# Graph network on one core: four moment buffers and spread kernel products in the spline passes, with edits at the ends of other stages

## The chip, the cores and the metric

The kernel runs as one program on one NeuronCore of a Trainium2 chip; the other cores take no part. The metric is the device time of one launch in microseconds (us), as the median of several executions. TensorE (PE in the profile, with PEld for its weight loads), VectorE (DVE), ScalarE (ACT), GpSimd (POOL) and SyncE (SP) run their own instruction streams and meet on semaphores. SP, ACT and POOL also start DMAs.

## The reference

A graph of 12500 nodes with 32 features and 212500 edges, sorted by destination, goes through four residual networks, each followed by a layer norm. Cut to what is computed:

```python
x = layernorm(x + gin(x))      # 2 x (segment_sum(h[src], dst) + h -> two linear layers)
x = layernorm(x + gcn(x))      # relu, then 2 x segment_sum(x[src] * norm, dst)
x = layernorm(x + spline(x))   # 3 spline convolutions with batch norm
x = layernorm(x + gat(x))      # attention over src, four heads, mean

def sconv(x, src, dst, basis, wi, W, R, b):       # one spline convolution
    z = einsum('nc,kco->nko', x, W)               # 64 kernels of 32 x 32
    msg = sum(basis[:, s, None] * z[src, wi[:, s]] for s in range(8))
    agg = segment_sum(msg, dst) / max(count, 1)
    return agg + x @ R + b
```

`basis` and `wi` come from three attributes of each edge. All arithmetic is float32.

## The kernel before, in words

**Tiles, halves, turns.** The edges lie in 1664 tiles of 128. Sixteen tiles make a *half*, four halves a *turn*: a pass over all edges is 104 halves. Rows of source nodes are fetched from a table in HBM by POOL, one indirect DMA for each tile (L740), into a ring of four buffers of a half each. SP loads the indices of a half (L586) once the ring's buffer is free. In a spline pass it first waits, in the same queue, until DVE has made the last basis product of the half before the last, to load the next basis (L597).

**Stages.** Two passes of the first network (`gin1`, `gin2`), two of the second (`gcn1`, `gcn2`), three spline passes (`sp1` to `sp3`) and the attention (`collect` and `apply`). Between two passes lie a node phase, norms, the store of a new table (`store_table`, L548, after one `table_ready`) and a `turn` that brings the node features to the layout that the sums start from.

**A spline pass (`moments`).** Each tile's gathered rows, weighed with four basis values (`weight_rows`, L1567), are multiplied on TensorE with the other sixteen basis values spread over twelve nearby nodes (`one_hot_basis`, L1778): one float32 matmul of 128x128 by 128x192 for each tile (L933) into one of four PSUM banks. DVE adds the result at the tile's place into a *moment buffer* in SBUF (`add_moments`, L1789; 128 rows, 16 kernel groups, 144 nodes). When a half is done, its moments are multiplied with the sixteen kernel groups on TensorE (`times_kernels`, L919) into one aggregate, which DVE adds to the accumulator (`add_aggregate`, L1797), and ACT clears the buffer (L1248). There are two moment buffers. The products of half k-1 are issued while half k runs, in four bursts of four behind tiles 5, 7, 9 and 11; the aggregate is added after tile 14. The order on each engine is written out by hand. TensorE issues tile t once DVE has added tile t-4.

**The first edge pass (`gin1`).** 13 turns of eight steps. In each step TensorE builds eight count matrices, ACT evicts them from PSUM (L1211) and stores them in HBM for the later passes; DVE builds the basis of a half of edges (L1525), which ACT stores at the start of the step, ahead of the evictions. The part of the sums that goes by count matrices (`dense`, L854, in units of four steps' counts read back) runs a turn late, so one unit is left at the end.

**The attention.** `collect` gathers table rows in five chunks of 24 halves of tiles (the last of 16); ACT passes them to HBM and keeps their scores. DVE makes each chunk's weights; `half_sums` (L1861 the one-hots of a half, L1867 four tiles' weighed rows, L953 their matmuls, L1855 the add) runs beside the next chunk's gathers. The node phase (L1064, 14 blocks of seven tiles), the last layer norm and the store of the output come after all chunks.

Of the kernel before, what the change touches and what calls it, by code (L numbers as in the profile page):

```python
# [30 lines left out]
P = 128  # L31
# [31 lines left out]
STEPS = 8  # L63
SPLIT1 = 3 * C + 1
# [11 lines left out]
SEAM = 8  # L76
HEADS = 4
# [48 lines left out]
def build(nc, x, src_tile, dst_tile, dst_base, half_base, src_row, dst_ext, attr_tile, gW1, gb1, gW2, gb2, gW3, gb3,  # L126
          gW4, gb4, sW, sR, sb_, sg, sbe, aw, fc_w, fc_b, abias, out):
    ctx = ExitStack()
    with ctx:
# [55 lines left out]
        def piece(p, r):  # L185
# [10 lines left out]
        weights = nodes[:, seg_at + (SCAL + HEADS) * MOST:seg_at + (SCAL + 2 * HEADS) * MOST]\  # L196
            .rearrange("p (c t) -> p c t", c=HEADS)
        seg_at += (SCAL + 2 * HEADS) * MOST
# [25 lines left out]
        mom = carve(2 * K12 * (GW + TW)).rearrange("p (h k n) -> p h k n", h=2, k=K12)  # L224
        vb = carve(SUB * K12 * TW).rearrange("p (s k j) -> p s k j", s=SUB, k=K12)
# [9 lines left out]
        after_row = carve(MOST)  # L235

# [90 lines left out]
        near_basis = ps[:, 7, 0:2 * G * KS].rearrange("p (h t k) -> p h t k", h=2, k=KS)  # L327

# [21 lines left out]
        mom_zero = Signal(sem("mom_zero"), {p: halves + 2 for p in SPLINE}, wide={})  # L350
# [28 lines left out]
        gathered = {p: [sem(f"got_{p}{r}") for r in range(RING)] for p in TABLE}  # L379
# [71 lines left out]
        def ring_uses(p, close, r):  # L451

            n = 0
            for q in PASSES[:PASSES.index(p)]:
                ring = ring_of(q, close)
                n += (near_halves(q) if close else halves) // ring if r < ring else 0
            return n

# [78 lines left out]
        def _(sp):  # L537
# [5 lines left out]
            def store_table(p):  # L543

                n = STORES.index(p) + 1
                src = {"gin2": tb_h, "gcn1": tb, "gcn2": tb, "collect": tb_att}.get(p, xc[:, :, :])
                sp.wait_ge(table_ready, n)
                sp.dma_start(TABLE[p].rearrange("(t p) c -> p t c", p=P), src).then_inc(stored, 16)  # L548

            def index_loads(p, close=True):  # L550
# [4 lines left out]
                if near and p == "gin1":  # L555
# [8 lines left out]
                    def turn_(i, ahead):  # L564
                        for o in range(STEPS):
                            k, h = STEPS * i + o, o % 2
                            if o < ahead:
                                load_idx(i, o + ring)
                            sp.wait_ge(bas_ready.sem, bas_ready.done(p, k - 2))
                            sp.dma_start(attr[:, h, :, :].rearrange("p t d -> p (t d)"),  # L570
                                         attr_tile[:, bass.ds(k * (G * 3), G * 3)]).then_inc(attr_in[h], 16)

                    for j in range(ring):
# [5 lines left out]
                with sp.Fori(0, turns) as i:  # L579
                    for j in range(hpt):  # L580
                        k, r, h = hpt * i + j, j % ring, j % 2
                        tile0 = k * G + first
                        use = (hpt // ring) * i + j // ring
                        if p != "apply":
                            sp.wait_ge(gathered[p][r], use * (16 * G))
# [40 lines left out]
            def collect_in_chunks():  # L626
# [19 lines left out]
                for q_ in range(q):  # L646
# [4 lines left out]
                    if late <= n // 2:  # L651
                        load_segments(q_ + 1)
                for j in range(chunk_halves(q)[1]):
                    load_rows(q, j)

            def rest(close):
# [20 lines left out]
                if not close:  # L677
                    sp.wait_ge(scal_copied.sem, scal_copied.done("collect", halves - 1))
                    for r in range(RING):
                        sp.wait_ge(rows_out[r], 16 * TURNS)  # L680
                    sp.wait_ge(table_ready, len(STORES) + 1)
                    index_loads("apply", close)
                sp.wait_ge(table_ready, len(STORES) + (1 if close else 2))
                full = NT - 1
                sp.dma_start(out[0:full * P, :].rearrange("(t p) c -> p t c", p=P),
                             xn[:, 0:full, :]).then_inc(out_stored, 16)
                sp.dma_start(out[full * P:N, :], xn[0:LAST_ROWS, full, :]).then_inc(out_stored, 16)
                sp.wait_ge(out_stored, 32)
# [5 lines left out]
        def _(pool):  # L694
# [14 lines left out]
            def gathers(p, close=True):  # L709
# [13 lines left out]
                if p != "gin1":  # L723
                    hold(pool, "pool", stored, 16 * (STORES.index(p) + 1))
                else:
                    hold(pool, "pool", ones_set, 1)
                with pool.Fori(0, turns) as i:
                    for j in range(hpt):
# [10 lines left out]
                        for t in range(G):  # L739
# [3 lines left out]
                            ).then_inc(gathered[p][r], 16)  # L743
# [9 lines left out]
        def _(pe):  # L753
# [103 lines left out]
            def near_gin1(p):  # L857
# [9 lines left out]
                def turn_(i, first=False):  # L867
                    for o in range(STEPS):
                        for x, (j, s) in enumerate(gin1_subs(o)):
# [5 lines left out]
                            for b in range(3 * x, min(3 * x + 3, OCT)):  # L875
                                build_counts(OCT * (STEPS * i + o) + b, b)
                        if not first:
                            dense(i - 1, o)
                            if o == STEPS - 1:
                                dense(i - 1, NCH - 1)  # L880
# [5 lines left out]
                for c in range(NCH):  # L886
                    dense(NEAR_TURNS[p] - 1, c)
# [19 lines left out]
            def moments(p):  # L907
# [4 lines left out]
                def times_kernels(k, h, part):  # L912

                    if part == 0:
                        hold(pe, "pe", mom_added.sem, mom_added.done(p, G * k - 1))
                        hold(pe, "pe", mom_zero.sem, mom_zero.done(p, k))
                        hold(pe, "pe", agg_added.sem, agg_added.done(p, k - 2))
                    for kk in range(part * SUBS, (part + 1) * SUBS):
                        last = nc.tensor.matmul(ps[0:C, 4 + h, 0:GW], wk[:, l, kk, :], mom[:, 1 - h, kk, 0:GW],  # L919
                                                start=(kk == 0), stop=(kk == K12 - 1))  # L920
                    if part == K12 // SUBS - 1:
                        last.then_inc(agg_ps.sem, 1)

                with pe.Fori(0, HALVES // 2) as i:
                    for h in range(2):
                        k = 2 * i + h
                        for t in range(G):
# [8 lines left out]
                            if t >= SUB and t % 2 == 1 and (t - SUB) // 2 < SUBS:  # L936
                                times_kernels(k, h, (t - SUB) // 2)
                for part in range(SUBS):
                    times_kernels(HALVES, 0, part)

            def half_sums(p, q):

                first, n, before = chunk_halves(q)
                with pe.Fori(0, n // 2) as i:
                    for h in range(2):
# [3 lines left out]
                        for t in range(G):  # L949
# [22 lines left out]
            def turn_weights(q):  # L972

                hold(pe, "pe", alpha_made, q + 1)
                for c in range(HEADS):
                    for r in range(SIZES[q] // P):
                        last = nc.tensor.transpose(ps[:, c, r * P:(r + 1) * P],
# [114 lines left out]
            def rest(close):  # L1092
# [18 lines left out]
                if close:  # L1111
                    for q in range(len(STARTS)):
# [3 lines left out]
                        half_sums("apply", q)  # L1116
                else:
# [4 lines left out]
                node_phase("apply", close)  # L1122
# [5 lines left out]
        def _(act):  # L1128
# [57 lines left out]
            def store_counts():  # L1186
# [11 lines left out]
                def turn_(i, first=False):  # L1198
# [1000 lines left out]
```

## Time and profile before

| | us |
|---|---|
| median of 3 runs | 20508.96 (20507.94 to 20543.09) |
| profiled execution | 20500.04 |
| span of its trace | 20498.3 |
| first edge pass (`gin1`) with its end | 126 to 2850 |
| three spline passes, without what lies between | 8260 to 11285, 11431 to 14487, 14630 to 17685 |
| attention: gathers and chunks | 17798 to 20424 |
| node phase, norm and store at the end | 20424 to 20498 |

Over the span PE is busy 50%, POOL 51%, DVE 35%, ACT 9%; the mean granted TensorE clock is 0.67 of full speed. A row of grouped instructions says how often a line ran, its busy time, the mean of one, and how long its engine had been idle just before, with what ended that idle time; "remote" stands for a semaphore whose sender the trace does not name, "issue" for time in which the engine waited for nothing that the trace shows. A row of a window gives a stretch, its length, then for PE, PEld, DVE, ACT and POOL the busy time and the number of instructions, then the granted clock, the DMA share and GB/s. A matmul or a weight load of float32 data runs in two passes, so a tile's matmul shows as two matmuls and two weight loads. In a timeline xN stands for N neighbouring instructions put together.

### The profile page before, as it was taken

The numbers are of one execution on the slowest core, as the hardware profiler recorded it, in microseconds if no ns is written. First come the engines' busy times: TensorE is split into PE (matmuls) and PEld (weight loads), VectorE is DVE, ScalarE is ACT, GpSimd is POOL, SyncE is SP. The second block draws the span as 40 slices with busy tenths as digits, with TensorE's granted clock in tenths as the row PEclk, the third lists the DMA queues.
The fourth block names the chain that finished last, engine by engine and source line by source line (L and its number), as shares of the span: only waits on it lengthen the run. The fifth ranks groups of instructions, "written<-read, shape, count | busy, mean of one in ns | idle before, by whom it ended". The sixth has DMA issues, their size and how long they took to land.

```text
span 20498.3 us, 218620 instructions
## 1 busy us (share of the span) xinstructions
PE 10201.3 (50%) x45542; PEld 6399.0 (31%) x45542; DVE 7244.4 (35%) x21322; ACT 1848.4 (9%) x1480; POOL 10358.5 (51%) x10674
## 2 busy tenths in 40 slices
PE   3444457675444444555555455555455555302224
PEld 1222222222333332333344343333333333202224
DVE  3333321222112112344444444444444444313347
ACT  3333320000000000000000000000000000000000
POOL 4444435554555554455554455555355555476773
PEclk6666667777766776666666666666666766556667
DMA  3444434343554554000000000000000000111121
GB/s 123 150 157 152 153 119 125 121 124 99 181 178 154 182 174 152 14 15 15 15 15 14 16 15 15 15 15 15 15 15 15 15 15 15 22 31 43 42 48 43
DMA packets 1184028, 1456.97 MB, mean 71 GB/s; under 512 B 415010, under 2 KB 627140, under 8 KB 1183173
## 3 DMA queue, kind: packets, MB, share of 16 engines
q10 hardware_dynamic: 565552, 1132.67, 15.8%
q0 software_dynamic: 338944, 197.81, 6.1%
q1 hardware_dynamic: 278678, 119.14, 2.6%
q14 instruction: 811, 6.64, 0.1%
q8 instruction: 43, 0.70, 0.0%
HBM read 1129.74 MB, written 319.05 MB: 71 GB/s over the span
## 4 chain that ended last, share of the span: by engine, by line
another core or an unknown queue 16%; issue 16%; PE 15%; DVE 9%; DVEq 5%; POOL 1%; ACT 0%; DMA 0%; SPq 0%; ACTq 0%; POOLq 0%
PE ps L933 9%; PE ps L919 4%; DVE work L1789 2%; DVE work L1778 1%; DVEq L1805 1%; DVE work L1567 1%; POOL work L740 1%; PE ps L953 1%; DVEq L1789 1%; DVEq L491 1%; DVEq L1793 1%; DVE nodes L1922 1%; DVEq L1806 1%; DVEq L492 0%
## 5 line engine op out<-in xcount | busy, mean ns | idle before, releaser
L740 POOL DMA_INDIRECT work<-tab_sp,idx x4992 | 4723.7, 946 | 4875.3 <-DMA idx<-in_src_tile 3022.8
L933 PE MATMUL ps<-work 128*128 128x192 f32 x9984 | 3388.4, 485 | 3879.3 <-DVE work L1789 1972.1
L933 PEld LDWEIGHTS ps<-work 128*128 128x128 f32 x9984 | 2357.5, 274 | 4825.0 <-DVE work L1789 2876.6
L1789 DVE TENSOR_TENSOR work<-work,ps 128x192 f32 x4992 | 1758.3, 352 | 4939.2 <-remote 3028.8
L740 POOL DMA_INDIRECT work<-tab_gcn,idx x1664 | 1589.9, 955 | 1392.7 <-PE ps L827 824.9
L740 POOL DMA_INDIRECT work<-tab_att,idx x1664 | 1788.2, 1075 | 836.6 <-issue 517.9
L854 PE MATMUL ps<-nodes,work 128*96 128x384 bf16 (+1 forms) x6664 | 1934.7, 413 | 445.7 <-issue 233.4
L919 PE MATMUL ps<-work,wk 128*32 128x144 f32 x10080 | 2001.7, 359 | 7.5 <-DVE work L1789 6.8
L740 POOL DMA_INDIRECT work<-in_x,idx x1248 | 1208.9, 969 | 1518.3 <-PE ps L827 1113.9
L1645 DVE TENSOR_TENSOR big<-big,ps 32x12 f32 (+2 forms) x3936 | 619.4, 157 | 3453.8 <-remote 1277.2
L839 PE MATMUL ps<-nodes 128*128 128x396 bf16 x2496 | 795.1, 463 | 1437.7 <-ACT nodes L1211 616.1
L1248 ACT ACTIVATE work<-zero 128x2496 f32<-128x2496 f32 x318 | 725.4, 2282 | 8398.8 <-remote 5223.8
L919 PEld LDWEIGHTS ps<-work,wk 128*32 128x32 f32 x10080 | 1261.3, 136 | 696.2 <-issue 425.0
L827 PE MATMUL ps<-work 128*32 128x12 f32 (+2 forms) x7872 | 573.3, 202 | 1755.6 <-DVE big L1645 1113.7
L740 POOL DMA_INDIRECT work<-tab_h,idx x1024 | 985.9, 963 | 860.0 <-PE ps L827 531.8
L1778 DVE TENSOR_TENSOR work<-work,ps 128x384 f32<-128x384 f32 x2496 | 1366.0, 547 | 14.4 <-issue 9.4
L854 PEld LDWEIGHTS ps<-nodes,work 128*96 128x96 bf16 (+1 forms) x6664 | 891.4, 140 | 1172.8 <-issue 873.2
L827 PEld LDWEIGHTS ps<-work 128*32 128x32 f32 (+2 forms) x7872 | 489.2, 140 | 2127.3 <-DVE big L1645 1284.8
L1709 DVE TENSOR_TENSOR big<-big,ps 96x12 f32 (+3 forms) x3360 | 551.6, 164 | 1698.7 <-issue 1256.9
L1211 ACT ACTIVATE nodes<-ps 128x1188 bf16<-128x1188 f32 x832 | 928.7, 1161 | 1746.6 <-remote 696.9
L1567 DVE TENSOR_TENSOR work<-work,ps 128x512 f32<-128x512 f32 x1248 | 848.1, 680 | 0.9 <-DVE ps L1771 0.5
L953 PE MATMUL ps<-work 128*128 128x144 f32 x3584 | 536.1, 313 | 603.1 <-issue 294.5
(225 smaller groups left out, 5693.4 us busy)
## 6 DMA issues: line engine op xcount, KB each, us to landing
nodes<-counts_d ACTq DMA_DIRECT2D x468, 1056.0 KB
counts_d<-nodes ACTq DMA_DIRECT2D x104, 2376.0 KB
nodes<-counts_d ACTq DMA_DIRECT2D x144, 1320.0 KB
work<-counts_d ACTq DMA_DIRECT2D x117, 1056.0 KB
work<-tab_sp,idx POOLq DMA_INDIRECT x4992
work<-basis_d SPq DMA_DIRECT2D x312, 160.0 KB, 2.2
work<-edge_rows SPq DMA_DIRECT2D x112, 320.0 KB
edge_rows<-work ACTq DMA_DIRECT2D x104, 320.0 KB
```

The costliest lines, as they stand in the source:

```text
L740: pool.indirect_dma_start(out=rows(p, r)[:, t, 0:ROW[p]], out_offset=None, in_=TABLE[p], in_offset=bass.IndirectOffsetOnAxis(ap=idx[:, r, ...
L827: last = nc.tensor.matmul(ps[0:m, bank, q * LW:(q + 1) * LW], row(q), oh_near(p)[:, h, s * SUB + q, :], start=True, stop=True)
L839: last = nc.tensor.matmul(ps[:, 3 * (b % 2) + q, 0:w], lo_oh[:, (b // SUB) % 2, b % SUB, :], code_oh[:, b % 4, q * w:(q + 1) * w], start=T ...
L854: last = nc.tensor.matmul(to, part[:, t, 0:m], got, start=(t == 0), stop=(t == NT - 1))
L919: last = nc.tensor.matmul(ps[0:C, 4 + h, 0:GW], wk[:, l, kk, :], mom[:, 1 - h, kk, 0:GW], start=(kk == 0), stop=(kk == K12 - 1))
L933: nc.tensor.matmul(ps[:, t % SUB, 0:K12 * TW], u0[:, s % 2, t % SUB, :], vb[:, t % SUB, :, :].rearrange("p k j -> p (k j)"), start=True, s ...
L953: last = nc.tensor.matmul(ps[:, 4 + h, 0:GW], weighed[:, s, t % SUB, :], near_half[:, h, t, :], start=(t == 0), stop=(t == G - 1))
L1211: nc.scalar.activation(out_[:, :, :, b, :], ps[:, 3 * (b % 2):3 * (b % 2) + 3, 0:CODES // 3] .rearrange("p q (m w) -> p q m w", w=LW), ACT ...
L1248: return nc.scalar.activation(mom[:, h, :, :], zero[:, :].unsqueeze(2).broadcast_to([P, K12, GW + TW]), ACT.Copy)
L1567: v.tensor_tensor(u0[:, s % 2, :, :].rearrange("p t (a c) -> p t a c", c=C), rows(p, r)[:, t0:t0 + SUB, 0:C].unsqueeze(2).broadcast_to([P, ...
L1778: v.tensor_tensor(vb[:, t % SUB:t % SUB + 2, :, :], bs[:, h, t:t + 2, KS:].unsqueeze(3).broadcast_to([P, 2, K12, TW]), oh_close[:, h, t:t ...
L1789: v.tensor_tensor(to, to, got, ALU.add).then_inc(mom_added.sem, 1)
```

## The change

- **Spline passes.** Four moment buffers in place of two (the two new ones in the free part of `nodes`), one for each half of a turn. The products are issued one by one: two behind each of tiles 3 to 6, one behind each of tiles 7 to 14. The loop on TensorE and on ACT is over turns of four halves. TensorE waits for all four clears at a pass's start and for no clear later. The aggregate is added after tile 15. Gathers report by four tiles (`landed`), and `weight_rows` waits for its own four.
- **First edge pass.** ACT waits for the basis and stores it after five of the eight evictions, and loads the attributes of the step after next from its own queue. In the first turn the last three steps issue nine products of the first unit, and each later turn uses its own unit, so none is left at the end.
- **Tables** are written and stored in two halves with a `table_ready` each. In `gin2` and `apply` the residual add and the centring of the layer norm are done block by block in the node phase.
- **Attention.** Blocks of nodes that no later chunk touches are finished after each chunk (`whole_blocks`: 2, 3, 3, 3, 3 blocks) with their norm, and the output is stored in two parts. The attention weights and the row of numbers 0 to 143 that the one-hots compare with stand in PSUM; `turn_weights` uses two banks in turn.

```diff
-                def times_kernels(k, h, part):
-                    if part == 0:
+                def times_kernel(k, r, kk):
+                    if kk == 0:
                         hold(pe, "pe", mom_added.sem, mom_added.done(p, G * k - 1))
-                        hold(pe, "pe", mom_zero.sem, mom_zero.done(p, k))
                         hold(pe, "pe", agg_added.sem, agg_added.done(p, k - 2))
-                    for kk in range(part * SUBS, (part + 1) * SUBS):
-                        last = nc.tensor.matmul(ps[0:C, 4 + h, 0:GW], wk[:, l, kk, :], mom[:, 1 - h, kk, 0:GW],
-                                                start=(kk == 0), stop=(kk == K12 - 1))
+                    ins = nc.tensor.matmul(ps[0:C, 4 + r % 2, 0:GW], wk[:, l, kk, :], mom_of[(r - 1) % RING][:, kk, 0:GW],
+                                           start=(kk == 0), stop=(kk == K12 - 1))
...
+                pe.wait_ge(mom_zero.sem, mom_zero.done(p, RING - 1))
...
-                            if t >= SUB and t % 2 == 1 and (t - SUB) // 2 < SUBS:
-                                times_kernels(k, h, (t - SUB) // 2)
+                            for _ in range(2 if SUB - 1 <= t < 2 * SUB - 1 else 1 if 2 * SUB - 1 <= t < G - 1 else 0):
+                                times_kernel(k, r, kernel)
+                                kernel += 1
...
-                            if t == G - 2:
-                                add_aggregate(k, h)
+                        add_aggregate(k, h)
```

```diff
                         for b in range(OCT):
+                            if b == SUB + 1:
+                                act.wait_ge(bas_ready.sem, bas_ready.done("gin1", k))
+                                act.dma_start(basis_d[:, bass.ds(k * (G * BASIS), G * BASIS)],
+                                              bas[:, h, :, :].rearrange("p t k -> p (t k)")).then_inc(bas_out[h], 16)
+                                if not (last and o >= STEPS - 2):
+                                    act.dma_start(attr[:, h, :, :].rearrange("p t d -> p (t d)"),
+                                                  attr_tile[:, bass.ds((k + 2) * (G * 3), G * 3)]).then_inc(attr_in[h], 16)
                             hold(act, "act", built.sem, built.done("gin1", OCT * k + b))
```

```diff
+            def whole_blocks(q):
+                _, n, before = chunk_halves(q)
+                hold(pe, "pe", agg_added.sem, agg_added.done("apply", before + n - 1))
+                for b in range(WHOLE[q - 1] if q else 0, WHOLE[q]):
+                    hold(pe, "pe", out_done.sem, out_done.done("apply", b - 2))
+                    for j in range(BT):
+                        t = b * BT + j
+                        last = nc.tensor.matmul(ps[:, 4 + b % 2, j * C:(j + 1) * C], acc[:, t * P:(t + 1) * P], wh[:, :],
+                                                start=True, stop=True)
+                    last.then_inc(out_ps.sem, 1)
...
-                    v.tensor_tensor(near_half[:, h, :, :], iota_f[:, :].unsqueeze(1).broadcast_to([P, G, GW]),
+                    v.tensor_tensor(near_half[:, h, :, :], places.unsqueeze(1).broadcast_to([P, G, GW]),
```

## Rows read from the trace of the kernel before

**Rows 1.** The page's costliest groups: line, operation, count | busy, mean ns | idle

```profile
L933 PE MATMUL ps<-work 128*128 128x192 f32 x9984 | 3388.4, 485 | 3879.3 <-DVE work L1789 1972.1
...
L1789 DVE TENSOR_TENSOR work<-work,ps 128x192 f32 x4992 | 1758.3, 352 | 4939.2 <-remote 3028.8
...
L919 PE MATMUL ps<-work,wk 128*32 128x144 f32 x10080 | 2001.7, 359 | 7.5 <-DVE work L1789 6.8
...
L1211 ACT ACTIVATE nodes<-ps 128x1188 bf16<-128x1188 f32 x832 | 928.7, 1161 | 1746.6 <-remote 696.9
```

**Rows 2.** What line L1789 waited for, 98 halves of pass 2: us, times

```profile
  remote: 948.3, 186
  PE ps L933: 352.3, 170
```

**Rows 3.** Timeline of one half, second spline pass: start, duration, operation, [idle before]

```profile
12609.03 0.95 POOL L740 DMA_INDIRECT work<-tab_sp,idx  x1 [9.49 <-DMA idx<-in_src_tile]
...
12624.04 0.36 DVE L1789 TENSOR_TENSOR work<-work,ps 128x192 f32 x1 [2.60 <-issue]
...
12628.26 0.35 DVE L1789 TENSOR_TENSOR work<-work,ps 128x192 f32 x1 [3.87 <-remote]
...
12628.96 0.95 POOL L740 DMA_INDIRECT work<-tab_sp,idx  x1 [0.30 <-issue]
...
12632.65 0.85 DVE L1789 TENSOR_TENSOR work<-work,ps 128x192 f32 x2 [2.98 <-remote]
...
12639.00 0.95 POOL L740 DMA_INDIRECT work<-tab_sp,idx  x1 [9.09 <-DMA idx<-in_src_tile]
```

**Rows 4.** Windows of one half, without and with gathers: stretch, us, each engine's busy

```profile
11243.91:11260.95 17.04, 14.62 (x65) 10.22 (x64) 12.07 (x31) 2.28 (x1) 0.00 (x0) 0.74 0.00 0
12608.36:12638.24 29.88, 15.46 (x65) 10.50 (x65) 12.19 (x32) 2.28 (x1) 15.13 (x16) 0.78 0.09 15
```

**Rows 5.** Groups by line of 19091 to 19164, sums while L1861 runs

```profile
L953 PE MATMUL ps<-work 128*128 128x144 f32 x458 | 60.6, 292 | 12.9 <-DVE work L1861 6.8 <-DVE work L1867 6.1
...
L740 POOL DMA_INDIRECT work<-tab_att,idx x41 | 57.7, 1408 | 38.1 <-DMA idx<-in_src_tile 25.9 <-issue 12.2
L1861 DVE TENSOR_TENSOR work<-iota_f,xc 128x2304 f32<-128x2304 f32 x15 | 38.2, 2546 | 0.7 <-issue 0.7
```

**Rows 6.** Groups by line of 19236 to 19345, sums between two L1861

```profile
L740 POOL DMA_INDIRECT work<-tab_att,idx x85 | 84.1, 990 | 25.9 <-issue 25.9
L953 PE MATMUL ps<-work 128*128 128x144 f32 x56 | 15.8, 464 | 91.6 <-issue 49.5 <-DVE work L1867 42.0
```

**Rows 7.** Timeline of the first edge pass: a batch's start, a step's first eviction

```profile
2710.23 0.94 POOL L740 DMA_INDIRECT work<-in_x,idx  x1 [12.53 <-PE ps L827]
...
2757.36 4.32 ACT L1211 ACTIVATE nodes<-ps 128x1188 bf16<-128x1188 f32 x4 [3.63 <-DVE bas L1525]
```

**Rows 8.** Window of one step of the first edge pass, no gathers running

```profile
2753.88:2767.42 13.54, 10.63 (x60) 5.23 (x59) 8.81 (x35) 8.74 (x8) 0.00 (x0) 0.75 0.78 272
```

**Rows 9.** Timeline of the first edge pass's end

```profile
2799.24 6.48 PE L854 MATMUL ps<-work 128*97 128x384 bf16 x22 [15.45 <-DVE big L1709]
...
2847.24 2.26 DVE L1709 TENSOR_TENSOR big<-big,ps 97x12 f32 x8 [0.82 <-DVE big L1709]
```

**Rows 10.** Timeline from a table's store to its first gather

```profile
11334.21 0.38 SPq L548 DMA_DIRECT2D tab_sp<-xc  x1
...
11346.13 0.95 POOL L740 DMA_INDIRECT work<-tab_sp,idx  x1 [111.09 <-issue]
```

**Rows 11.** Timeline of the second spline pass's start

```profile
11430.45 4.46 ACT L1248 ACTIVATE work<-zero 128x2496 f32<-128x2496 f32 x2 [2.05 <-PE ps L1012]
...
11433.61 2.92 PE L933 MATMUL ps<-work 128*128 128x192 f32 x8 [3.28 <-DVE work L1778]
```

**Rows 12.** Timeline of the kernel's end

```profile
20423.81 38.37 PE L1064 MATMUL ps<-wh,big 128*128 128x32 f32 x196 [0.85 <-DVE big L1855]
...
20485.64 9.78 SPq L687 DMA_DIRECT2D out<-xn  x1
```

More of the change, by code:

```diff
@@ L76 @@
 SEAM = 8
+WHOLE = (2, 5, 8, 11, BLOCKS)
 HEADS = 4
@@ L378, in build @@
         basis_in = [sem("basis_in0"), sem("basis_in1")]
-        gathered = {p: [sem(f"got_{p}{r}") for r in range(RING)] for p in TABLE}
+        gathered = {p: [sem(f"got_{p}{r}") for r in range(RING)] for p in TABLE if p not in SPLINE}
+        landed = [[sem(f"landed{r}{s}") for s in range(SUBS)] for r in range(RING)]
         rows_in = [sem("rows_in0"), sem("rows_in1")]
@@ L546, in store_table @@
                 src = {"gin2": tb_h, "gcn1": tb, "gcn2": tb, "collect": tb_att}.get(p, xc[:, :, :])
-                sp.wait_ge(table_ready, n)
-                sp.dma_start(TABLE[p].rearrange("(t p) c -> p t c", p=P), src).then_inc(stored, 16)
+                for half in range(2):
+                    tiles = slice(half * NT // 2, (half + 1) * NT // 2)
+                    sp.wait_ge(table_ready, 2 * n - 1 + half)
+                    sp.dma_start(TABLE[p].rearrange("(t p) c -> p t c", p=P)[:, tiles, :], src[:, tiles, :]).then_inc(stored, 16)
             def index_loads(p, close=True):
@@ L723, in gathers @@
                 if p != "gin1":
-                    hold(pool, "pool", stored, 16 * (STORES.index(p) + 1))
+                    hold(pool, "pool", stored, 32 * (STORES.index(p) + 1))
                 else:
@@ L1216, in turn_ @@
                                       staged_counts[:, h, :].rearrange("p (c n) -> p c n", c=NCH)).then_inc(counts_out[h], 16)
-                    load_piece(i, 0)
+                    if not last:
+                        load_piece(i + 1, 0)
                 turn_(0, first=True)
-                with act.Fori(1, NEAR_TURNS["gin1"]) as i:
+                with act.Fori(1, NEAR_TURNS["gin1"] - 1) as i:
                     turn_(i)
-                for c in range(1, NCH):
-                    load_piece(NEAR_TURNS["gin1"] - 1, c)
+                turn_(NEAR_TURNS["gin1"] - 1, last=True)
             def load_counts(p):
@@ L1563, in weight_rows @@
                         hold(dve, "dve", mom_ps.sem, mom_ps.done(p, SUB * (g - 2) + SUB - 1))
+                        hold(dve, "dve", landed[r][s], rows_landed(p, turn + 1))
                     else:
@@ L1594, in edge_pass @@
                         if p in SPLINE:
-                            hold(dve, "dve", gathered[p][r], (i + 1) * (16 * G))
+                            for s in range(SUBS):
+                                hold(dve, "dve", landed[r][s], rows_landed(p, i + 1))
                             hold(dve, "dve", basis_in[h], (2 * i + (r // 2 + 1)) * 16 + 16 * (HALVES // 2) * SPLINE.index(p))
```

223 lines of the change are left out of this document (141 added, 82 removed).

## The prediction, made before the changed kernel was built or run

> **What bounds the kernel now.** I read the costliest groups of the page first, then what ended the idle time of the costliest line, then one half in order of time, then the same loop where no gathers run. The three spline passes own the first rows [rows 1]: 4992 moment matmuls on TensorE (two passes each, so x9984) and 5040 products by the kernels (x10080); L1789, the add of one tile's moments on DVE, is busy 1758 us and idle before it 4939 us. In a window of 98 halves of the second pass that idle time is 948.3 us put down to "remote" and 352.3 us to TensorE [rows 2], together 13.3 us of a half.
>
> Where it sits is seen in time [rows 3]. A half takes 29.9 us [rows 4]. POOL starts its sixteen gathers at 12609.03 and the last starts at 12628.96. DVE waits 2.60 us before the add of tile 6, 3.87 before tile 7, 2.98 before tile 8, and goes on without stops from 12632.65, 2.7 us after the end of the last gather; POOL's next batch waits for an index load (9.09 us) that SP issues when DVE has made the last pair of the half, at tile 11. So the cycle is a ring: gather batch 20 us, 3 us until TensorE's results are free, tiles 8 to 11 on DVE 3 us, index load 3 us: 29 us. When POOL has finished and the same half runs alone it takes 17.0 us, with the same 65 matmul records, the same bursts of products and nearly no stall [rows 4]. What DVE waits for is therefore results of TensorE that come late only while POOL gathers without a gap.
>
> The stage of attention shows it twice more. Where DVE's one-hot (L1861, 2.55 us, both inputs in SBUF) runs, POOL issues 41 gathers in 73 us and TensorE does 458 matmuls [rows 5]; where it doesn't, POOL issues 85 in 109 us and TensorE does 56, with 112 weight loads and matmuls in all, 1.3 for each gather [rows 6]. I call this the record rule: beside dense gathers TensorE completes about one record (a weight load or a matmul) per microsecond, after a first credit.
>
> **The change part by part.** The sum is made against the profiled execution, 20500.0 us (span 20498.3); the median of the runs is 20509.0.
>
> *Products spread over the half.* Counts stay: 4 records a tile and 4 a product, 128 a half, as the 65 and 65 of [rows 4] say. The order changes. Tiles 0 to 3 are issued when a batch begins, so before, the add of tile 6 needs 28 records since then (tiles 4 and 5, four products, tile 6), tile 7 needs 32, tile 8 needs 52. After, two products follow each of tiles 3 to 6 and one each of tiles 7 to 14: tile 4 needs 12, 5 needs 24, 6 needs 36, 7 needs 48, 8 needs 56. Before, tiles 6 and 7 arrive 15.0 and 19.2 us after the batch began [rows 3], 4 records in 4.2 us. By that pace record 36 comes at about 23.5 us, as late as the release. DVE would then stand at tile 6 or 7 at the release where it stood at 8, and the ring grows by one or two adds with what lies between them. That is 12.2 us of DVE work in a half [rows 4], 0.76 us a tile, at least, and 17.0/16 = 1.07 with the waits of the half without gathers: +0.8 to +2.1 us a half. At the other end the results behind a release come all at once, so a product queued there had run already; if the stall belongs to bursts of 16 records in front of a tile, it goes, and the half falls to between 20 (POOL's batch alone) and 26 us. Four buffers take the wait for the cleared buffer off TensorE's products and give ScalarE's 2.28 us clear three halves instead of one, but no row shows DVE waiting for it. The hold before product 0 asks for the add of tile 15, which tile 3's own wait asked already; the aggregate's add moves from tile 14 to behind tile 15, after its last product, one DVE operation of 0.3 us either way. Four waits for landed rows replace one, hidden because the ring is ahead. Between the ends I take +0.3 us, near the record rule because [rows 5, 6] show it in another loop, and below its strict count because queued records had begun: 312 halves, **+94** (ends -2900 and +650).
>
> The Trainium skill, "SBUF — State Buffer", section "Who interferes with whom", says that DMA never contends with a compute engine and that only the port pair of VectorE and GpSimd does. By it gathers could not hold TensorE and the stall would be the order's, and the first rival would be the forecast. The two halves of [rows 4] speak against it: 29.9 us beside gathers, 17.0 without, one program.
>
> *First edge pass, late wait.* Its cycle is a gather batch and 12.5 us of wait for TensorE's sums [rows 7]; in that free stretch a step takes 13.54 us [rows 8], of which ScalarE waits 3.63 for the basis before its first eviction [rows 7]. After, the wait stands behind five evictions of 1.16 us, which hide it. Then DVE (8.81 busy) and ScalarE (8 evictions, 9.3) and their hand-overs decide, and I take 2.3 of the 3.6 us. 1248 gathers are 78 batches: **-180** (0 if the step's end is set by the gathers' stretch, -400 if also the steps inside them gain; all of this wait in the pass is bounded by L1211's 1746.6 us of idle [rows 1]). The attribute load moves from SP's queue to ScalarE's: one more issue of about 0.4 us a step, in time that is idle.
>
> *Own units.* The last unit's products with their loads and 32 adds at the pass's end, 2799.2 to 2849.5 [rows 9], go: -50. Turn 0 gains nine products and their adds, some 15 to 20 us in steps that aren't full: **-32**.
>
> *Stores in halves.* From a store's issue to the first gather lie 11.9 us [rows 10]; with its first half sent earlier about half remains in front: -6 at six tables, **-35** (0 to -60). Adding and centring inside the blocks of the second node phase hides four operations of 3.4 us beside TensorE: **-14**.
>
> *Start of a spline pass.* TensorE waits for four clears instead of DVE for two. The two take 4.46 us and begin at 11430.45, 3.2 us before the first matmul [rows 11]; four end at 11439.6: +6 a pass, **+18**.
>
> *The end.* After the last chunk come 196 matmuls in 38.4 us, the norm, and a store: 74.6 us [rows 12]. With 21 tiles left it is 38.4·42/196 = 8 us of matmuls, 5 us of norm and a small store: **-58**. Eleven blocks enter the earlier chunks, 30 us of TensorE and 19 of DVE, most of it beside gathers: **+30** (0 to +60).
>
> *One-hot and weights read from PSUM.* DVE no longer holds POOL. In [rows 5] a gather costs 73/41 = 1.8 us, in [rows 6] 1.28; by rows alone POOL gains some 200 us over the stage. But that slow POOL is what lets TensorE run: with dense gathers a half's 64 records (16 tiles of 4) take some 60 us at the pace of [rows 6] and 5 at that of [rows 5]. Then the sums of a chunk fall behind, ScalarE stops in front of the next chunk's scores, the gathers stop, and only then the sums run. Ends -200 and +300; I take **+80**.
>
> The Trainium skill, "GPSIMD Engine Reference", section "Key points", names a VectorE instruction with two SBUF inputs as what contends with GpSimd; by it this edit is a plain gain and the sum would be 280 us lower. The trace agrees with the contention (1.8 against 1.28 us), not with the gain, as long as TensorE stands as in [rows 6].
>
> Sum: 94 - 180 - 32 - 35 - 14 + 18 - 58 + 30 + 80 = -97, so **20403**, given as 20400; its own range is 20150 to 20650.
>
> **Rivals.** *A, the bursts were the stall.* Four products in front of two tiles hold DVE; spread, each tile has at most two. For it: waits sit exactly at tiles 6, 7 and 8, behind bursts. Against: 17.0 us with the same bursts. Half of 20 to 26 us: 312 times 3.9 to 9.9 is 1200 to 3100 less: 17200 to 19100 with the other edits, up to 20100 if only a part goes.
>
> *B, fewer tiles before the release.* The strict count: DVE stands at tile 6 or 7 when POOL's batch ends. It decides as soon as the add of tile 7 moves behind the last gather. +1.2 us a half is +375 in place of 94, and attention starved at +200 in place of 80: 20403 + 281 + 120 = 20800 (20600 to 21000). For it: the records counted above. Against: only that results behind the release come together.
>
> *C, the late wait doesn't do what it says.* If the first pass is paced by its gathers the 180 us stay: 20580.
>
> **How the numbers follow.** Chances: forecast 0.46, A 0.27, B 0.22, C 0.05. About 0.2% (41 us) is what a measurement of this kernel can tell from no change. Of the forecast's own range 0.33 lies clearly below, 0.08 within, 0.05 above; A is faster; B slower; C 0.03 within, 0.02 above. Faster 0.60, same 0.11, slower 0.29. The range leaves out the lower part of A and the tip of B: 18700 to 20900.
>
> **What will show it.** Right: halves of 29 to 30 us with DVE's idle moved from tiles 6 to 8 to 5 to 7, and a release still 2.7 us behind the last gather. A: no wait before an add inside a batch, and halves near POOL's 20 us. B: halves over 30.5 us. First pass: ScalarE's wait for the basis gone and free steps of 11 to 12 us. End: about 17 us behind the last chunk. Attention: gathers at 1.25 us throughout, and the sums' groups of four tiles 20 us apart. The prediction is wrong if the half changes by more than 1.5 us.

## The result and the profile after

The changed kernel takes 21422.9 us (21398.7 to 21437.9) against 20514.8 us (20492.1 to 20559.2) on the same chip: 1.0438 times the time before, 95% interval 1.0427 to 1.0450. It is slower by 908 us, where 20400 us was forecast, and above the range of 18700 to 20900. From the first gather of a stage to the first gather of the next, the two traces differ like this:

| stage | before, us | after, us | difference |
|---|---|---|---|
| `gin1` with node phase (to `gin2`'s first gather) | 2952.7 | 2879.5 | -73 |
| `gin2`, `gcn1`, `gcn2` with what follows | 5176.1 | 5179.3 | +3 |
| three spline passes with what follows | 9637.1 | 10467.9 | +831 |
| attention to the end | 2700.6 | 2848.6 | +148 |

The spline passes are the loss: 3349, 3362 and 3352 us from first to last gather where they took 3074, 3091 and 3079. A half of the second pass, as a mean from each half's first add to the next half's, takes 32.06 us; before it took 29.42. One half of the changed kernel in time (start, duration, operation, idle before):

```profile
13218.12 0.94 POOL L758 DMA_INDIRECT work<-tab_sp,idx  x1 [11.45 <-DMA idx<-in_src_tile]
...
13230.32 0.35 DVE L1875 TENSOR_TENSOR work<-work,ps 128x192 f32 x1 [1.69 <-issue]
...
13237.10 0.94 POOL L758 DMA_INDIRECT work<-tab_sp,idx  x1 [0.31 <-issue]
13239.02 0.35 DVE L1875 TENSOR_TENSOR work<-work,ps 128x192 f32 x1 [6.71 <-remote]
13241.19 0.35 DVE L1875 TENSOR_TENSOR work<-work,ps 128x192 f32 x1 [1.82 <-remote]
...
13248.22 0.35 DVE L1875 TENSOR_TENSOR work<-work,ps 128x192 f32 x1 [1.20 <-PE ps L950]
...
13249.64 0.95 POOL L758 DMA_INDIRECT work<-tab_sp,idx  x1 [11.60 <-DMA idx<-in_src_tile]
13249.78 0.35 DVE L1875 TENSOR_TENSOR work<-work,ps 128x192 f32 x1 [0.67 <-PE ps L950]
```

L1875 is the add that was L1789. The row at 13230.32 is tile 5. When the batch has ended (13238.0) DVE makes the add of tile 6, where it made that of tile 8 in [rows 3]. From there it has five tiles to go to tile 11, behind which SP can load the next indices, and the next batch starts 10.6 us after tile 6's add; in [rows 3] it starts 6.4 us after tile 8's. The adds of tiles 13 (13248.22) and 14 (13249.78) wait for TensorE, and tile 13 comes just before the next batch, where tile 15 did. The same stretches as windows (length, then PE, PEld, DVE, ACT, POOL busy, granted clock, DMA share, GB/s):

```profile
13218.10:13249.60 31.50, 20.40 (x66) 10.97 (x66) 12.46 (x31) 2.28 (x1) 15.34 (x16) 0.66 0.08 14
13239.00:13249.60 10.60, 7.31 (x19) 3.40 (x20) 5.92 (x15) 0.00 (x0) 0.00 (x0) 0.50 0.07 16
```

The free stretch (the one without gathers) of the half in [rows 3], in the kernel before:

```profile
12632.65:12639.00 6.35, 3.91 (x12) 2.88 (x12) 5.13 (x15) 2.28 (x1) 0.00 (x1) 0.70 0.11 27
```

A half has 66 matmul records, 65 in [rows 4]; only their order changed. In the free stretch TensorE now runs at the lower of its two clocks (0.50, 1.2 GHz; the mean was 0.70 before) and is busy 7.3 of 10.6 us. A tile and a product for each tile come 1.56 us apart there (adds at 13246.66, 13248.22, 13249.78), more than DVE's 0.76 us, hence the waits of 1.20 and 0.67 us. What L1875 waited for in the whole second pass (us, times), against [rows 2]:

```profile
  issue: 618.7, 298
  PE ps L950: 558.1, 522
  remote: 464.8, 103
```

"remote" has halved, the waits named after the moment matmul (L950) have grown, and "issue", 149.4 us before, is now the largest: DVE stops at many tiles for a little. In all the idle time before the adds grew only from 15.2 to 15.8 us a half. Most of the rest of the loss stands in front of DVE's other work, the weighing of rows (L1655, before L1567) above all, which hardly waited before; first the changed kernel's second pass, then the one before:

```profile
L1655 DVE TENSOR_TENSOR work<-work,ps 128x512 f32<-128x512 f32 x416 | 283.2, 681 | 143.0 <-issue 131.3 <-PE ps L950 11.4 <-DVE ps L1857 0.3
```

```profile
L1567 DVE TENSOR_TENSOR work<-work,ps 128x512 f32<-128x512 f32 x413 | 280.7, 680 | 0.0
```

That is 1.4 us a half; the basis products (L1864, before L1778) wait 0.9 us a half where they waited 0.07.

The end of the kernel did get short. The store of the last part lands 20 us behind the last sums (21389) and the tail of the first edge pass is gone: its last add ends at 2785.8, 17 us behind the pass's last count store; [rows 9] end at 2849.5, 68 us behind theirs (2781.2). The last add of that pass and the issue of the last store:

```profile
2785.61 0.17 DVE L1796 TENSOR_TENSOR big<-big,ps 97x12 f32 x1 [0.48 <-DVE big L1796]
```

```profile
21402.28 2.13 SPq L705 DMA_DIRECT2D out<-xn  x1
```

### The profile page after: what moved, and what is told of

It reads as the page before. It is cut to its first block and busy times, and to the rows that moved or that the text cites. A ratio compares the mean times of both kernels' runs of the same rounds, so it can differ in the third digit from the quotient of the medians.

```text
span 21409.7 us, 219490 instructions
## 1 busy us (share of the span) xinstructions
PE 11580.7 (54%) x45542; PEld 6237.0 (29%) x45542; DVE 7380.3 (34%) x21489; ACT 1873.8 (9%) x1498; POOL 10215.9 (48%) x10674
## 3 DMA queue, kind: packets, MB, share of 16 engines
q10 hardware_dynamic: 580240, 1135.18, 15.2%
## 5 line engine op out<-in xcount | busy, mean ns | idle before, releaser
L950 PE MATMUL ps<-work 128*128 128x192 f32 x9984 | 4246.9, 542 | 3381.6 <-DVE work L1864 1755.4
L950 PEld LDWEIGHTS ps<-work 128*128 128x128 f32 x9984 | 2403.3, 290 | 4996.3 <-issue 3240.2
L758 POOL DMA_INDIRECT work<-tab_att,idx x1664 | 1641.8, 987 | 1098.8 <-issue 519.8
L1875 DVE TENSOR_TENSOR nodes<-nodes,ps 128x192 f32 x2496 | 881.6, 353 | 2636.4 <-remote 871.9
L1875 DVE TENSOR_TENSOR work<-work,ps 128x192 f32 x2496 | 881.9, 353 | 2459.3 <-issue 1075.4
L1864 DVE TENSOR_TENSOR work<-work,ps 128x384 f32<-128x384 f32 x2496 | 1368.8, 548 | 266.0 <-issue 247.7
L935 PE MATMUL ps<-nodes,wk 128*32 128x144 f32 x5088 | 1411.1, 398 | 2.7 <-DVE nodes L1875 2.7
L935 PE MATMUL ps<-work,wk 128*32 128x144 f32 x4992 | 1401.6, 401 | 0.0
L971 PE MATMUL ps<-work 128*128 128x144 f32 x3584 | 588.0, 330 | 937.6 <-DVE work L1953 523.8
L1655 DVE TENSOR_TENSOR work<-work,ps 128x512 f32<-128x512 f32 x1248 | 849.6, 681 | 443.2 <-issue 414.8
```

The lines of the kernel that those rows point to most:

```text
L758: pool.indirect_dma_start(out=rows(p, r)[:, t, 0:ROW[p]], out_offset=None, in_=TABLE[p], in_offset=bass.IndirectOffsetOnAxis(ap=idx[:, r, ...
L935: ins = nc.tensor.matmul(ps[0:C, 4 + r % 2, 0:GW], wk[:, l, kk, :], mom_of[(r - 1) % RING][:, kk, 0:GW], start=(kk == 0), stop=(kk == K12 ...
L950: nc.tensor.matmul(ps[:, t % SUB, 0:K12 * TW], u0[:, s % 2, t % SUB, :], vb[:, t % SUB, :, :].rearrange("p k j -> p (k j)"), start=True, s ...
L971: last = nc.tensor.matmul(ps[:, 4 + h, 0:GW], weighed[:, s, t % SUB, :], near_half[:, h, t, :], start=(t == 0), stop=(t == G - 1))
L1655: v.tensor_tensor(u0[:, s % 2, :, :].rearrange("p t (a c) -> p t a c", c=C), rows(p, r)[:, t0:t0 + SUB, 0:C].unsqueeze(2).broadcast_to([P, ...
L1864: v.tensor_tensor(vb[:, t % SUB:t % SUB + 2, :, :], bs[:, h, t:t + 2, KS:].unsqueeze(3).broadcast_to([P, 2, K12, TW]), oh_close[:, h, t:t ...
```

## The experiments

Ratios are to the kernel before on the same chip, with their 95% interval. The runs were made on chips whose time of the kernel before differs by 1.6% (20313 to 20631 us), so ratios are compared between chips, and microseconds on one chip alone. Expectations in microseconds were written for the first chip (20515 us before); the time that a ratio gives there is added where it matters.

**1. Bursts again (e1_bursts).** In the changed kernel:

```diff
-                            for _ in range(2 if SUB - 1 <= t < 2 * SUB - 1 else 1 if 2 * SUB - 1 <= t < G - 1 else 0):
+                            for _ in range(SUBS if t >= SUB and t % 2 == 1 and (t - SUB) // 2 < SUBS else 0):
```

> The changed kernel with the products put back into four bursts of four behind tiles 5, 7, 9 and 11, and nothing else undone. Order theory (beside gathers TensorE's results come at a slow pace, so the count of weight loads and matmuls in front of a tile's result decides at which tile DVE stands when a batch of gathers ends): the half goes back from 32.1 to 29 to 30 us, DVE stands at tile 8 again, and the kernel takes 20550 to 20750 us. Rival (the four buffers, the landing by four tiles or the longer loop on TensorE cost the time): the half stays at 31.5 to 32.5 us and the kernel at 21300 to 21450 us.

1.0041 (1.0024 to 1.0059), 20396 us; on the first chip that would be 20599, as expected. The half is 29.07 us with four moment buffers, the longer loop and the landing by four tiles all in place, so none of these is the cost; the order is.

```profile
12633.92 0.35 DVE L1875 TENSOR_TENSOR work<-work,ps 128x192 f32 x1 [2.47 <-remote]
...
12634.28 0.94 POOL L758 DMA_INDIRECT work<-tab_sp,idx  x1 [0.30 <-issue]
...
12638.28 0.85 DVE L1875 TENSOR_TENSOR work<-work,ps 128x192 f32 x2 [2.94 <-remote]
...
12644.55 0.94 POOL L758 DMA_INDIRECT work<-tab_sp,idx  x1 [9.32 <-DMA idx<-in_src_tile]
```

Tile 7 comes before the last gather (12634.28) and tile 8 behind it, as in [rows 3].

**2. Products late (e2_late).** The changed kernel with `range(2 if 2 * SUB - 1 <= t < G - 1 else 0)`, two products behind each of tiles 7 to 14.

> The changed kernel with two products behind each of tiles 7 to 14 and none before. Order theory: tile 6 needs no product in front of it, tile 8 needs 28 records where it needed 56, so DVE stands at tile 9 or 10 when the batch ends and the half is 27 to 29.5 us; kernel 19950 to 20650 us. Rival (TensorE's work in the stretch without gathers sets the half, and two products a tile are too much there): 31 to 34 us a half, kernel 21100 to 22000 us.

1.0126 (1.0105 to 1.0147), 20559 us (20773 on the first chip, above the 20650 expected); half 29.53 us. Both theories had a part: DVE stands at tile 8 or 9 when most batches end, not at 9 or 10, but tiles 13 to 15 then wait 0.97, 0.63 and 0.91 us for TensorE (means of the pass), and what was won inside the batch is lost outside it.

**3. Attention operands in SBUF (e3_sbuf).** The changed kernel with `weights` in `nodes` and `places = iota_f[:, :]`, as before.

> The changed kernel with the attention weights and the row of numbers for the one-hots read from SBUF again. If DVE's two SBUF inputs, by holding POOL, are what let TensorE run there: gathers take 1075 ns in the mean again and not 987, the sums of chunks 0 and 2 take 250 and 180 us and not 380 and 416, and the kernel is 100 to 150 us below the changed one, 21270 to 21320 us. Rival (the blocks of nodes finished after each chunk cost the stage its time): gathers slow down and the stage gets longer or stays, 21400 to 21550 us.

1.0289 (1.0270 to 1.0309), 20891 us. From the attention's first gather to the end it takes 2682 us, in experiment 1 on the same chip, with PSUM operands, 2846: 164 us, a little more than expected. Groups of the attention's gathers, first the changed kernel, then this one:

```profile
L758 POOL DMA_INDIRECT work<-tab_att,idx x1664 | 1641.8, 987 | 1098.8 <-issue 519.8 <-DMA idx<-in_src_tile 477.0 <-ACT nodes L1324 102.1
...
L1953 DVE TENSOR_TENSOR work<-work,ps 128x512 f32<-128x512 f32 x322 | 205.2, 680 | 893.7 <-remote 792.6 <-issue 77.4 <-PE ps L971 23.4
```

```profile
L759 POOL DMA_INDIRECT work<-tab_att,idx x1663 | 1777.8, 1069 | 879.4 <-issue 521.7 <-DMA idx<-in_src_tile 318.3 <-ACT nodes L1325 39.4
...
L1953 DVE TENSOR_TENSOR work<-work,nodes 128x512 f32<-128x512 f32 x384 | 245.4, 689 | 481.0 <-remote 249.4 <-issue 153.6 <-DMA work<-edge_rows 60.5
```

A gather takes 987 ns without DVE's hold and 1069 with it, and still the stage is shorter with the hold: L1953, the weighing that needs TensorE's last result, waits 793 us for "remote" in the one and 249 in the other. From first to last weighing the sums of chunks 1 to 3 take 198, 254 and 122 us here and 437, 421 and 201 in the changed kernel, those of chunk 0 408 and 338, so not every chunk gained. A rival, that reading PSUM itself slows the sums, can be looked for in the last chunk's sums, which run after all gathers; first the changed kernel, then this one:

```profile
L1953 DVE TENSOR_TENSOR work<-work,ps 128x512 f32<-128x512 f32 x64 | 39.7, 676 | 0.6 <-PE ps L971 0.6
```

```profile
L1953 DVE TENSOR_TENSOR work<-work,nodes 128x512 f32<-128x512 f32 x64 | 40.0, 684 | 1.1 <-PE ps L972 1.1
```

Those 64 weighings span 79.1 and 79.9 us: without gathers the place of the operands makes no difference.

By the ratio the whole kernel gained 306 us on the first chip's time, almost twice the stage's 164 (21108 us, below the 21270 expected). Part of the rest lies in the spline passes, which this edit doesn't touch: 9860 us for the three here, 10063 in the changed kernel on the first chip. On its own chip, against experiment 1 (9210), the spread order costs 651 us. Whether the chip makes that smaller than on the first isn't shown.

**4. Paced gathers (e4_paced).** The kernel before, with a wait in front of every fourth gather of a spline pass:

```diff
                         for t in range(G):
+                            if p in SPLINE and t % SUB == 0:
+                                hold(pool, "pool", u_ready.sem, u_ready.done(p, SUBS * (k - 2) + t // SUB + 1))
                             pool.indirect_dma_start(
```

> The kernel before, with one wait more in front of every fourth gather of the spline passes: POOL starts the next four gathers of a half only when DVE has weighed the rows of one group more, two halves behind. The sixteen gathers no longer follow each other without a gap. Theory (TensorE's results are held up only in a long run of gathers without a gap): results come in every gap, the waits of 2.7 to 5.3 us before tiles 6, 7 and 8 go, a half takes 22 to 27 us, kernel 18200 to 19800 us. Rival (each gather costs TensorE a fixed time, whenever it comes): the half stays at 29 to 30 us or grows, kernel 20450 to 21200 us.

0.9587 (0.9558 to 0.9616), 19480 us. A wait was added and 835 us went.

```profile
12220.70 0.94 POOL L742 DMA_INDIRECT work<-tab_sp,idx  x1 [5.75 <-DVE work L1569]
...
12229.74 0.95 POOL L742 DMA_INDIRECT work<-tab_sp,idx  x1 [0.30 <-issue]
12230.91 0.36 DVE L1791 TENSOR_TENSOR work<-work,ps 128x192 f32 x1 [4.37 <-PE ps L935]
...
12232.31 0.36 DVE L1791 TENSOR_TENSOR work<-work,ps 128x192 f32 x1 [0.91 <-remote]
...
12234.51 0.95 POOL L742 DMA_INDIRECT work<-tab_sp,idx  x1 [3.83 <-DVE work L1569]
```

The runs of gathers are now 8 or 12 long, with gaps of 4 to 6 us, and DVE's adds go on in each gap. The half is 26.9 us, near the upper end of what was expected: results come where a gap comes, and the gaps are POOL's idle time.

**5. Half the gathers (e7_half_gathers).** The kernel before, gathers of odd tiles left out in the spline passes (`range(0, G, 2)`, waits halved; the other work stays, on what the buffer held).

> The kernel before with every second gather of the spline passes left out (the rows of odd tiles are what lay in the buffer; all other work is there). Theory: a batch is 10 us and ends before TensorE's first results are used up, so the waits before tiles 6 to 8 shrink to what the half without gathers has; a half takes 17 to 21 us, a pass 1800 to 2200, kernel 16900 to 17900 us. Rival (the bursts of products make DVE wait, whatever POOL does): 27 to 30 us a half and 20000 us or more.

0.8539 (0.8525 to 0.8553), 17355 us; half 20.3 us, a pass 2045 to 2120 us. With the same bursts and the same matmuls:

```profile
11615.80 0.94 POOL L740 DMA_INDIRECT work<-tab_sp,idx  x1 [9.43 <-DMA idx<-in_src_tile]
...
11624.55 0.94 POOL L740 DMA_INDIRECT work<-tab_sp,idx  x1 [0.30 <-issue]
11626.26 0.35 DVE L1789 TENSOR_TENSOR work<-work,ps 128x192 f32 x1 [3.72 <-PE ps L933]
11627.36 0.36 DVE L1789 TENSOR_TENSOR work<-work,ps 128x192 f32 x1 [0.74 <-remote]
```

The wait before tile 6 ends 0.8 us behind the last gather, now 10.5 us after the batch's start instead of 15, and tiles 7 and 8 hardly wait. The end of the gathers frees the results, not the end of a burst: rival A is out.

**6. The late wait alone (e8_late_wait).** The kernel before, with ScalarE's wait for the basis and its store moved behind five evictions.

> The kernel before with one edit of the change alone: ScalarE waits for the basis and stores it behind five evictions. The prediction's term: 180 us less, ratio 0.990 to 0.993. Rival (steps of the first edge pass are set by DVE and TensorE, and the wait moves to the evictions): the wait for the basis is gone from the rows, a free step still takes 13.5 us, and the ratio is 0.998 to 1.002.

0.9965 (0.9951 to 0.9979), 20247 us: 65 us less, between the two expectations. What the evictions waited for (us, times), in the kernel before and then here:

```profile
  remote: 696.9, 145
  DVE bas L1525: 607.0, 59
  issue: 254.0, 47
  PE ps L839: 188.6, 235
```

```profile
  remote: 863.7, 129
  PE ps L839: 671.9, 341
  issue: 106.6, 28
```

The basis is gone from the list, where it stood with 607.0 us, and the wait for TensorE's next count matrix has grown from 188.6 to 671.9. A free step of the changed kernel still takes 13.7 us (13.54 in [rows 8]).

**7. Pacing with the change's other edits (e5_paced_mix).** The changed kernel with bursts, SBUF operands and the pacing of experiment 4.

> The changed kernel with three things undone or added: products in four bursts again, attention operands in SBUF again, and the gathers of the spline passes paced by groups of four as in e4_paced. If the effects add up: e4_paced stood 0.959 of the kernel before, the gains of the first edge pass, the stores and the end are 0.003 to 0.008 more, so a ratio of 0.948 to 0.957. Rival (pacing works only with two moment buffers and the aggregate's add at tile 14): 0.97 or above.

0.9597 (0.9581 to 0.9613), 19487 us, just above the expected 0.948 to 0.957 and the same as experiment 4: on top of the pacing the rest of the change gained nothing that can be told.

**8. All passes paced (e6_paced_all).** As 7, and in the linear passes the second to fourth group of a half wait:

```diff
+                            if near and t % SUB == 0 and t:
+                                hold(pool, "pool", sums_ready.sem, sums_ready.done(p, SUBS * (k - ring) + SUBS - 1 + t // SUB))
```

> e5_paced_mix with the gathers of the four linear passes paced too: the second to fourth group of a half wait until one group more of older sums is done. Theory (a long run of gathers holds TensorE up there as well): free stretches come inside the batch, the first edge pass falls from 2690 us to 2100 to 2500 and each other linear pass by 50 to 250 us; kernel 300 to 1000 us below e5_paced_mix. Rival (the linear passes are set by DVE and TensorE, and a pause of POOL only delays the gathers): within 50 us of e5_paced_mix or slower.

0.9075 (0.9058 to 0.9092), 18437 us: 1050 us below experiment 7, a little more than expected. From first to last gather the four linear passes take 2192, 1597, 1266 and 1277 us where they took 2649, 1796, 1440 and 1444. In the first pass:

```profile
L763 POOL DMA_INDIRECT work<-in_x,idx x1188 | 1175.2, 989 | 899.3 <-PE ps L850 318.3 <-issue 314.6 <-remote 266.4
```

That is the stretch from 126 to 2200 us: 1188 gathers, where the kernel before had done 960.

**9 to 11, on one chip (e9_both_undone, e10_spread_paced, e11_after_again).** Both costly edits undone, then the spread order with all passes paced, then the changed kernel itself.

> The changed kernel with both costly edits undone: products in four bursts again and the attention operands in SBUF again, no pacing. If spread and PSUM operands are the two costs and the rest of the change is a gain, and if the effects add: the ratios 1.004 (bursts) + 1.029 (SBUF) - 1.044 (the change) give 0.989, range 0.985 to 0.994. Rival (the rest of the change gains nothing): 0.997 to 1.003.

0.9963 (0.9951 to 0.9976), 20553 us. Between the two expectations, at the edge of the rival's: the rest of the change gains 78 us, less than a sum of the ratios gave.

> e6_paced_all with the products spread as the change has them, in place of the bursts. Theory (the order costs because results are held up in long runs of gathers): with runs broken up the order costs less than the 2.1 to 2.6 us a half it cost without pacing; half of 26.5 to 28.5 us, kernel at 0.905 to 0.93 of the kernel before. Rival (a spread order costs TensorE the same anywhere): 2.1 us a half and more over e6_paced_all, 0.94 or above.

0.9068 (0.9053 to 0.9083), 18721 us, half 27.2 us. With the runs of gathers broken up the order costs nothing that can be told from experiment 8 (0.9075, 26.9 us).

> The changed kernel itself, unedited, beside the two others on one chip, so that ratios of one chip can be set against each other. 1.035 to 1.045 of the kernel before; from e9_both_undone to this one the spread and the PSUM operands together should cost 850 to 1050 us.

1.0463 (1.0446 to 1.0481), 21588 us: a little above the expected ratio, and 1035 us above experiment 9, within what was expected. In the two traces (21581 and 20515 us) 844 of the difference lie in the three spline passes (3376, 3375, 3386 us against 3092, 3092, 3109), 172 in the attention to the end, 21 in the stretches behind the spline passes and 29 before them.

The halves side by side, from the adds of the second spline pass (the half as the mean of all 103 steps from one half to the next; the waits, from tile 1 on, as means, the first add behind the batch as the most frequent and its time as a median of the middle 92 halves):

| kernel | half, us | adds that wait over 1 us inside the batch | first add behind the batch's end | its time after the batch's start, us |
|---|---|---|---|---|
| before | 29.4 | 6, 7 | 8 | 23.0 |
| changed | 32.1 | 4, 5 | 6 | 22.9 |
| 1, bursts | 29.1 | 6, 7 | 8 | 22.9 |
| 2, late | 29.5 | 5, 6, 7 | 8 | 22.7 |
| 3, SBUF, spread | 31.3 | 4, 5 | 6 | 22.8 |
| 5, half the gathers | 20.3 | none | 6 | 10.5 |

The last column is the point: it is POOL's 20 us (10 us) and what follows, whatever the order; the order decides only which add it is.

## Why the prediction was wrong

**The mechanism was found, the step that failed is the size.** "Between the ends I take +0.3 us, near the record rule ... and below its strict count because queued records had begun": the products' term was +94 us and measures +820 on the first chip, +844 on another (experiment 11 against 9) and +651 on a third (3 against 1). The strict count said that DVE would stand at tile 6 or 7 where it stood at 8, and so it stands at 6 (experiments 1 and 11). That queued products have begun buys nothing: DVE needs the result, and in every kernel of the table with all its gathers the results come about 23 us after the batch's start.

Even the strict count, +0.8 to +2.1 us a half, is reached or passed: 2.1, 2.6 and 2.7 us (651, 820 and 844 over 312 halves). It left out the free stretch. There a tile now has a product behind it, TensorE's clock stands at 0.50, and the adds of tiles 13 to 15 wait 1.20, 0.67 and 1.20 us; before, they didn't wait. So the next batch starts when DVE has added tile 13 instead of tile 15, and DVE reaches fewer tiles in it. Rival B was priced by one term where there were two (its time, 20600 to 21000 us, is passed too); its point of decision, the add of tile 7 moving behind the last gather, is what happened, and it had been given 0.22.

**Rival A** fell to experiment 5 as its counter-argument said: the same bursts, 20.3 us. The sentence that leaned on the Trainium skill ("SBUF — State Buffer", "Who interferes with whom": DMA never contends with a compute engine) would have made A the forecast. No run shows a port or a memory as what contends here; but results of TensorE do come late beside gathers, and experiments 4, 5 and 8 (against 7) change nothing of TensorE's own work and gain 0.84, 3 and 1 ms.

**One-hot and weights in PSUM:** +80 forecast (-200 to +300), 164 to 172 measured (experiments 3 and 9 to 11). The direction held, the size was a choice between wide ends: the slower POOL went with the shorter stage. That POOL's pace is the reason is argued from the sums, which are as fast with either operands once the gathers are over; no run has PSUM operands beside paced gathers. The rule of the Trainium skill ("GPSIMD Engine Reference", "Key points") agrees with the trace on the contention (1069 against 987 ns); the gain that the prediction drew from it has the wrong sign.

**Late wait:** -180 forecast, -65 (-42 to -100) measured. The step that failed is "which hide it": the wait was hidden and most of its time passed to the evictions' wait for TensorE. Rival C had the result in part, by another cause (the gathers).

**Own units:** the tail of 50 us went, and `gin1` from first to last gather, which the late wait alone makes 60 us shorter (2602 us against 2662 in experiment 5, same chip), is only 14 us shorter in the changed kernel. Experiment 7, on that chip too and with all edits of the pass, needs 49 us more than experiment 6 from the pass's first eviction to its last: 27 in the first turn, where 15 to 20 were allowed for, and 22 in later ones, whose cause (the own units, or the attribute load on ScalarE's queue) isn't shown. To `gin2`'s first gather only 7 us are left of the 32 forecast. **Stores in halves:** -35 forecast; the stretches from last gather to first gather shrink by 12 (with the -14 of the blocks in the node phase), 5 and 1 us in the linear passes and grow by 0 to 3 between the spline passes and 7 behind the third. **Start of a spline pass:** +6 each forecast, and the first add stands 5 to 8 us later behind the first gather. **The end** with the blocks in earlier chunks: -28 forecast, -43 in the stretch behind the last gather with SBUF operands (203 us against 246 in experiments 3 and 4, same chip), and the chunks themselves show no cost (2479 against 2494). Together the side edits came to 78 us (experiment 9) where their terms sum to 271.

So of the 1005 us that the sum (-97) lies below the measured +908, about 730 are the products' term, 190 the side edits and 85 the operands in PSUM; the terms come from different chips, and the split is rough.

**Still open:** what inside the chip holds the results back, and how many it lets through before it does. TensorE's own records start long before: the matmuls of tiles 8 and 9 in [rows 3] stand at 12625.47 to 12626.39, their adds from 12632.65 on. The updates of the semaphore by which TensorE reports a tile, as far as the trace keeps them, come late as well (four of them between 12632.41 and 12632.60), so DVE isn't slow to see them; what holds the matmul's end or its report back, the runs don't show.

## What to carry to other kernels

When an engine waits for another whose records show that it had long begun, look at what a third engine does in that stretch, and run the same loop where the third is silent: 17.0 against 29.9 us said it here before any experiment. When results are released at a fixed point of a cycle, ask of a new order only how far the consumer gets before that point, and what is left after it. A producer that runs far ahead may be worth slowing down: waits in front of every fourth gather of three passes took 4% from the kernel before (experiment 4), and with seven passes paced the changed kernel without its two costly edits stands 9% below it (experiment 8).

## What the runs showed of the hardware

Beside sixteen indirect gathers in a row, 1.25 us apart, results of TensorE reach another engine late, and several at once 0.8 to 3.1 us behind the end of the last gather in the halves shown; with eight in a row, half the gathers left out, the cycle was 20.3 us instead of 29.4, with gaps behind 8 or 12 of them 26.9. Not expected was how far this reaches: the linear passes, with bfloat16 products, gained 167 to 457 us each from the same pacing. And two DVE inputs in SBUF, which slow POOL's gathers by 8%, went with a stage 164 to 172 us shorter.
